# A two-layer decoder on one core: another order of bank uses in a cross attention, and shared units moved among the experts

## What was changed

In the cross attention the extra products take other slots: the four projections now follow each other, the query products form two pairs of slots, two of this turn's value products come later, and the positions product of the routing moves from slot 17 to slot 22. The routing generator has one more place to stop and is advanced over slots 12 to 25; GpSimd's sends shift with it. The sum of the turn's second output comes ahead of the generator's step.

In the mixture four units instead of five come before the experts, with six banks instead of two; the last pair's routing takes its transposes and logits together behind the first piece, and VectorE advances the generator in blocks. The other four units lie beside the experts at three of eight places a turn, in six turns, where three units lay at every place of two turns.

```diff
--- before.py
+++ after.py
@@ -688,7 +688,7 @@
 
     E, GROUPS, TOP, CAP, FACTOR = 64, 8, 8, 256, 2.5
     PLACES = 64 * 256
-    UNITS, BEFORE = B // 4, 5
+    UNITS, BEFORE = B // 4, 4
     PSUM = ["rx", "rl", "rc"]
 
     def __init__(self, k, ctx, gate, ebias):
@@ -832,6 +832,7 @@
         for u in range(2):
             last = dve.max(self.best8[:, u, :], masked[:, u, :])
         link(last)
+        yield
         dve.sem_inc(self.passed, 1)
         for u in range(2):
             last = dve.match_replace(left[:, u, :], self.best8[:, u, :], masked[:, u, :], -3.0e38)
@@ -945,14 +946,14 @@
     WEIGH_AT = {3: (0, 0), 9: (0, 1), 16: (1, 0), 22: (1, 1)}
     Y_AT = {13: 0, 24: 1}
     X_AT = 4
-    P_AT = {5: 0, 7: 1, 11: 2, 12: 3}
-    Q_AT = {14: 0, 15: 1, 19: 2, 21: 3}
-    V0_AT = {17: (0,), 18: (1, 2), 20: (3,), 23: (4,), 25: (5,)}
-    V1_AT = {0: 0, 1: 1, 2: 2, 4: 3, 6: 4, 8: 5}
-    ROUTED_X, ROUTED_L, ROUTED_C = 8, 10, 17
-    CHOOSE_AT = (12, 13, 14, 15, 16, 18, 19, 20)
-    FIRST = 4
-    PACE = [22, 23, 24, 25] + [SLOTS + n for n in range(3, 15)]
+    P_AT = {5: 0, 6: 1, 7: 2, 8: 3}
+    Q_AT = {10: 0, 11: 1, 17: 2, 18: 3}
+    V0_AT = {15: 0, 19: 1, 20: 2, 21: 3, 23: 4, 25: 5}
+    V1_AT = {0: 0, 1: 1, 2: 2, 4: 3, 12: 4, 14: 5}
+    ROUTED_X, ROUTED_L, ROUTED_C = 8, 9, 22
+    CHOOSE_AT = {12: 1, 13: 1, 16: 1, 18: 1, 20: 1, 22: 1, 23: 1, 24: 1, 25: 1}
+    FIRST = 2
+    PACE = [SLOTS + n for n in (1, 2, *range(4, 18))]
     with ExitStack() as ctx:
         def sb(n, shape):
             return ctx.enter_context(nc.sbuf_tensor(f"{name}_{n}", shape, F32))
@@ -981,7 +982,7 @@
         routed = {"rx": ROUTED_X, "rl": ROUTED_L, "rc": ROUTED_C}
         order = [(X_AT, 0, "xT")] + [(n, 1, f"p{j}") for n, j in P_AT.items()]
         order += [(n, 2, f"q{r}.{j}") for n, j in Q_AT.items() for r in range(HT)]
-        order += [(n, 3, f"v0.{m}") for n, ms in V0_AT.items() for m in ms]
+        order += [(n, 3, f"v0.{m}") for n, m in V0_AT.items()]
         led = [name for _, _, name in order]
         order += [(n, 4, name) for n, name in own.items()] + [(n, 5, name) for name, n in routed.items()]
         mr = Ring(k, 6, 2).plan([name for _, _, name in sorted(order)]).ends(TURNS, [*own.values(), *routed])
@@ -1164,8 +1165,7 @@
                         if nxt and n in Q_AT:
                             queries(Q_AT[n], i + 1)
                         if nxt and n in V0_AT:
-                            for m in V0_AT[n]:
-                                values(0, m, i + 1)
+                            values(0, V0_AT[n], i + 1)
                         if this and n in V1_AT:
                             values(1, V1_AT[n], i)
                         if this and n in Y_AT:
@@ -1248,8 +1248,7 @@
                         if nxt and n in Q_AT:
                             move_queries(Q_AT[n], i + 1)
                         if nxt and n in V0_AT:
-                            for m in V0_AT[n]:
-                                move_values(0, m, i + 1)
+                            move_values(0, V0_AT[n], i + 1)
                         if this and n in V1_AT:
                             move_values(1, V1_AT[n], i)
                         if prev and n == ROUTED_X:
@@ -1310,10 +1309,11 @@
                         if this and n == 14:
                             dve.wait_ge(biased, i * 2 + 2)
                             add(0, i)
-                        if prev and n in CHOOSE_AT:
-                            next(choosing, None)
-                    if this:
-                        add(1, i)
+                        if this and n == SLOTS - 1:
+                            add(1, i)
+                        if prev:
+                            for _ in range(CHOOSE_AT.get(n, 0)):
+                                next(choosing, None)
 
                 statistics(0)
                 apply(0)
@@ -2778,9 +2778,10 @@
     Q, E = 8, 64
     TURNS = E // Q
     PIECES, BEFORE, LAST = 4, r.BEFORE, B // 2 - 1
-    BESIDE = -(-PIECES * (UNITS - BEFORE) // Q)
-    ROUTED_X, ROUTED_L, ROUTED_C = 0, 1, 5
-    CHOOSE_AT = {2: 1, 3: 2, 4: 1, 5: 1, 6: 1, 7: 2}
+    BESIDE_AT = (3, 5, 7)
+    BESIDE = -(-PIECES * (UNITS - BEFORE) // len(BESIDE_AT))
+    ROUTED_C = 4
+    CHOOSE_FIRST, CHOOSE_AT = 2, {1: 4, 3: 3}
     NW = 2 * KC * 128 + D
     with ExitStack() as ctx:
         def sb(n, shape, dt=F32):
@@ -2803,8 +2804,10 @@
         added, sums_loaded = [sem(f"added{n}") for n in range(2)], [sem(f"sums_loaded{n}") for n in range(4)]
         y_free, silu_done, passed, summed = sem("y_free"), sem("silu_done"), k.passed, sem("summed")
         names = [f"{a}{t}" for t in range(IT) for a in "gu"] + [f"y{n}" for n in range(NB // 2)]
-        sbanks = Banks(k, 6, 2).plan(names)
-        sbanks.done(UNITS)
+        early_banks = Banks(k, 2, 6).plan(names)
+        early_banks.done(BEFORE)
+        late_banks = Banks(k, 6, 2).plan(names)
+        late_banks.done(UNITS - BEFORE)
         rb = Banks(k, 0, 1).plan_from(LAST, Routing.PSUM)
         rb.done(1)
         xb = Banks(k, 0, 2).plan([f"x{q}" for q in range(Q)])
@@ -2820,8 +2823,14 @@
 
         def beside(n, i):
 
-            q = BEFORE * PIECES + i * Q + n if isinstance(i, int) and i >= 0 else UNITS * PIECES
+            if n not in BESIDE_AT or not isinstance(i, int) or i < 0:
+                return None, None
+            q = BEFORE * PIECES + i * len(BESIDE_AT) + BESIDE_AT.index(n)
             return divmod(q, PIECES) if q < UNITS * PIECES else (None, None)
+
+        def shared_banks(j):
+
+            return (early_banks, j) if j < BEFORE else (late_banks, j - BEFORE)
 
         rows = r.rows.rearrange("(p n) d -> p n d", n=2 * E)
         with nc.Block() as block:
@@ -2836,7 +2845,7 @@
                 r.all_sent(sp)
                 for q in range(6):
                     if q < BEFORE:
-                        sbanks.wait_full(sp, f"u{IT - 1}", q)
+                        early_banks.wait_full(sp, f"u{IT - 1}", q)
                     sp.dma_start(xg[:, q], rows[:, 2 * q:2 * q + 2, :]).then_inc(x_loaded[q], 16)
 
                 def turn(i, this, nxt, first):
@@ -2902,6 +2911,7 @@
             def _(pe):
                 pe.wait_ge(s_loaded, 48)
                 def shared_piece(j, part):
+                    sbanks, t_of = shared_banks(j)
                     if part == 0:
                         if j < BEFORE:
                             pe.wait_ge(x_loaded[j], 16)
@@ -2909,7 +2919,7 @@
                             pe.wait_ge(late_loaded, (UNITS - BEFORE) * 16)
                     if part < IT:
                         for nm, ws in (("g", sg), ("u", su)):
-                            sbanks.wait_free(pe, f"{nm}{part}", j)
+                            sbanks.wait_free(pe, f"{nm}{part}", t_of)
                             for c in range(KC):
                                 last = pe.matmul(sbanks.at(f"{nm}{part}", 128, NB * S),
                                                  ws[:, c, part * 128:(part + 1) * 128], (sx[:, j] if j < UNITS - 1 else x_last)[:, c, :],
@@ -2917,7 +2927,7 @@
                             sbanks.fill_done(last, f"{nm}{part}")
                     else:
                         n = part - IT
-                        sbanks.wait_free(pe, f"y{n}", j, *[f"u{t}" for t in range(IT)])
+                        sbanks.wait_free(pe, f"y{n}", t_of, *[f"u{t}" for t in range(IT)])
                         for b in range(2):
                             for t in range(IT):
                                 s0 = (2 * n + b) * S
@@ -2927,9 +2937,8 @@
 
                 for q in range(BEFORE * PIECES):
                     shared_piece(*divmod(q, PIECES))
-                    if q == ROUTED_X:
+                    if q == 0:
                         r.turn_x(pe, rb, LAST)
-                    if q == ROUTED_L:
                         r.logits(pe, rb, LAST)
                     if q == ROUTED_C:
                         r.positions(pe, rb, LAST)
@@ -2986,17 +2995,16 @@
             @block.scalar
             def _(act):
                 def shared_gate(j, part):
+                    sbanks, t_of = shared_banks(j)
                     if part < IT:
-                        sbanks.wait_full(act, f"g{part}", j)
+                        sbanks.wait_full(act, f"g{part}", t_of)
                         sbanks.move_done(act.activation(s_gated[:, part, :], sbanks.at(f"g{part}", 128, NB * S),
                                                         ACT.Silu), f"g{part}")
 
+                r.move_x(act, rb, LAST)
+                r.exponent(act, rb, LAST)
                 for q in range(BEFORE * PIECES):
                     shared_gate(*divmod(q, PIECES))
-                    if q == ROUTED_X:
-                        r.move_x(act, rb, LAST)
-                    if q == ROUTED_L:
-                        r.exponent(act, rb, LAST)
 
                 def move_x(q, i):
                     xb.wait_full(act, f"x{q}", i)
@@ -3034,21 +3042,24 @@
```

(9 more changed lines are left out.)

## The program it belongs to

```python
def _L1_xattn_ref(q, kv, Wq, Wk, Wv, Wo, bo):      # q (32,100,256), kv (32,361,128), 16 heads of 64
    qh, kh, vh = heads(q @ Wq), heads(kv @ Wk), heads(kv @ Wv)
    attn = softmax(einsum('bhnd,bhmd->bhnm', qh, kh) * scale)
    return merge(einsum('bhnm,bhmd->bhnd', attn, vh)) @ Wo + bo

def _route(x_flat, gate_weight, e_bias):           # 64 experts in 8 groups, 4 groups kept, 8 experts a token
    scores = sigmoid(x_flat @ gate_weight.T);  sfc = scores + e_bias
    group_scores = top_k(sfc.reshape(T, 8, 8), 2)[0].sum(-1)
    gmask = mask of top_k(group_scores, 4)
    _, topk_idx = top_k(where(gmask, sfc, 0), 8)
    topk_w = take(scores, topk_idx);  return topk_idx, topk_w / topk_w.sum(-1) * 2.5

def _moe_forward(...):                             # at most 256 tokens an expert, in order of token
    h = silu(xe @ w1) * (xe @ w3);  ye = h @ w2    # xe (64,256,256), inner width 128
    out = segment_sum(vals * weight, token)
    shared = silu(x @ shared_gate.T) * (x @ shared_up.T) @ shared_down.T      # inner width 256
    return out + shared
```

## Where the time went without the edit

| what | value |
|---|---|
| time, median of 3 runs | 3505.53 us (3504.18 to 3509.81) |
| the profiled execution, its own time | 3534.54 us |
| its span in the trace | 3532.7 us |
| TensorE (PE) busy | 3268.9 us, 93% of the span |
| VectorE (DVE) busy | 1881.3 us, 53% |
| ScalarE (ACT) busy | 1651.1 us, 47% |
| GpSimd (POOL) busy | 783.1 us, 22% |
| mean granted TensorE clock | 0.972 of full speed |

### One profiled run, no edit

The page is one execution under the profiler, slowest core; times in us unless marked ns, Lnnn a source line. Parts: engine busy times, 40 slices in busy tenths (PEclk is TensorE's granted clock), DMA queues, the critical chain, the costliest instruction groups (busy, mean ns, idle before and its releaser), DMA issues. The chain is left out here.

```text
span 3532.7 us, 76494 instructions
## 1 busy us (share of the span) xinstructions
PE 3268.9 (93%) x24554; PEld 2422.2 (69%) x24555; DVE 1881.3 (53%) x5145; ACT 1651.1 (47%) x4616; POOL 783.1 (22%) x854
## 2 busy tenths in 40 slices
PE   8999997999999798999998989999999999979982
PEld 6777775666666565777776767677777776756761
DVE  4555554777777644222224645566556656543333
ACT  4555554666666420222222346666666666621220
POOL 1000000000000000333332110232232232334774
PEclk9999998999999899999999999999999999989996
DMA  8500001200000142111113000110000000114884
GB/s 273 141 0 0 0 0 73 83 11 8 11 10 11 48 131 81 30 31 31 29 21 89 0 3 10 34 31 18 11 15 13 10 14 13 41 49 116 222 208 132
DMA packets 136402, 181.21 MB, mean 51 GB/s; under 512 B 36156, under 2 KB 108601, under 8 KB 135308
## 3 DMA queue, kind: packets, MB, share of 16 engines
q1 hardware_dynamic: 84112, 133.96, 12.4%
q0 software_dynamic: 45760, 26.67, 4.8%
q10 hardware_dynamic: 6460, 19.66, 1.5%
HBM read 116.11 MB, written 103.61 MB: 62 GB/s over the span
## 5 line engine op out<-in xcount | busy, mean ns | idle before, releaser
L1270 DVE TENSOR_REDUCE e_nmx<-PS 128x1 f32<-128x361 f32 x416 | 221.4, 532 | 399.5 <-PE PS L1116 350.2
L1622 ACT ACTIVATE b_p<-PS,b_nmx 100x361 f32<-100x361 f32 x512 | 267.1, 568 | 151.0 <-DVE b_nmx L1704 151.0
L1116 PE MATMUL PS<-e_cT,e_qT 128*128 128x361 f32 x832 | 336.6, 487 | 0.0
L892 POOL DMA_INDIRECT slot_rows<-r_row,r_rows_now x256 | 256.3, 1001 | 360.4 <-DVE e_p L1277 306.6
L1221 ACT ACTIVATE e_pT<-PS 121x384 f32<-121x384 f32 (+1 forms) x416 | 198.7, 478 | 220.1 <-PE PS L1123 210.4
L2637 PE MATMUL PS<-c_wgu,c_tile_xT 128*128 x912 | 291.0, 462 | 1.4 <-ACT c_tile_xT L2692 1.4
L1123 PEld LDWEIGHTS PS<-ident,e_p 128*121 128x121 f32 x1248 | 199.8, 186 | 104.4 <-issue 9.1
L1704 DVE TENSOR_REDUCE b_nmx<-PS 100x1 f32<-100x361 f32 x512 | 243.8, 526 | 47.4 <-PE PS L1468 47.3
L1226 ACT ACTIVATE e_p<-PS,e_nmx 128x361 f32<-128x361 f32 x416 | 232.3, 559 | 36.1 <-DVE e_nmx L1270 36.0
L1475 PEld LDWEIGHTS PS<-ident,b_p 100*121 100x121 f32 x1536 | 188.7, 185 | 62.7 <-ACT b_pT L1606 32.6
L1475 PE MATMUL PS<-ident,b_p 100*121 100x100 f32 x1536 | 223.6, 280 | 8.2 <-ACT b_pT L1606 6.1
(11 more groups left out here) (339 smaller groups left out, 6470.8 us busy)
## 6 DMA issues: line engine op xcount, KB each, us to landing
f_w<-in_f_W SPq DMA_DIRECT2D x64, 384.0 KB
slot_rows<-a_empty SPq DMA_DIRECT2D x1, 21504.0 KB, 65.3
f_xg<-slot_rows SPq DMA_DIRECT2D x64, 336.0 KB
c_wgu<-in_c_GU ACTq DMA_DIRECT2D x8, 1408.0 KB, 16.6
sum<-X SPq DMA_DIRECT2D x2, 3200.0 KB, 57.7
f_sums<-sum SPq DMA_DIRECT2D x16, 400.0 KB
b_cT<-in_ctx_T SPq DMA_DIRECT2D x32, 181.5 KB, 2.3
e_cT<-in_ctx_T SPq DMA_DIRECT2D x32, 181.5 KB, 2.4
```

Of the source, the lines that this page charges most:

```text
L892: pool.indirect_dma_start(out=self.rows, in_=self.row[:, u, :], in_offset=None, out_offset=bass.IndirectOffsetOnAxis(ap=self.rows_now[:, u ...
L1116: sr.fill_done(pe.matmul(sr.at(f"s{m}", ROWS, CTX), qT[:, at:at + ROWS], cT[:, u, 0:CTX], start=True, stop=True), f"s{m}")
L1270: dve.tensor_reduce(nmx[:, m:m + 1], sr.at(f"s{m}", ROWS, CTX), AX.X, ALU.max, negate=True).then_inc(max_ready, 1)
L1622: sr.move_done(act.activation(p[:, g % 2, a, 0:CTX], sr.at(f"s{g}{a}", S, CTX), ACT.Exp, bias=nmx[:, g, a:a + 1]), f"s{g}{a}")
```

## Forecast, written ahead of the run

TensorE was taken to set the pace in the second cross attention and GpSimd's scatters among the experts once TensorE has no shared pieces; 23 + 10 + 10 = 43 us off 3505.5 gave 3462 us, range 3440 to 3488.

## Timing with the edit

The kernel now needs 1.5% less time.

The changed kernel takes 3453.73 us (median of 4, 3452.34 to 3457.27), the kernel before 3507.67 us (median of 4): 54 us less, ratio 0.9845 with a 95% interval of 0.9832 to 0.9859. The prediction was 3462 us, with 3440 to 3488.

What follows compares the result with a forecast made beforehand.

Steps and rivals of the forecast that it cites:

- Two waits of TensorE for banks in the attention should go: Second cross attention: waits for y0's sum, 18.3 us, and the routing's key step, 11.3 us, both go; 26 of 29.6 us counted.
- Less 3 us at the end of the attention: End of the attention stage: the last routing step now follows the last sum, taking 3 us off the 26 counted.
- the experts start about 10 us sooner: Mixture before the experts: routing runs ahead of most shared work and one unit fewer precedes, so experts start 10 us sooner.
- Among the experts 10 us gained: Mixture's experts: faster first experts give about 15 us, the longer stretch with pieces costs about 5, so 10 us gained.
- The slow start that I priced: Start of the experts before the change: only 13 scatters in the first 50 us, against 26 in 50 us without shared pieces.
- The 5 us that I charged for a longer stretch with pieces: Among the experts: the longer stretch with shared pieces costs about 5 us, against about 15 us from faster first experts.
- The sum: Whole kernel: 23 + 10 + 10 = 43 us gained, 3505.5 - 43 = 3462 us.
- An attention term: Second cross attention: 26 us of bank waits removed less 3 us at the stage's end, entered in the sum as 23 us.
- The slower case: Attention waits only move banks, and six turns with pieces run at 4.6 us an expert: 3512 us; slower by over 0.2% 0.04.

## Review

### Why the prediction was right, and which of its terms were not

The main cause of the measured 54 us is that TensorE no longer waits for PSUM banks in the cross attention. With that part of the change alone the kernel took 3468.0 instead of 3508.1 us, 40 us less (30 to 47 by the interval). In the loop over the attention's turns TensorE was idle 31.3 of 881.9 us in the old order and 0.0 of 848.0 in the new one, and the whole stage went from 1046.7 to 1004.7 us. The rest is the placement of the shared pieces among the experts: the mixture's part alone took 3492.2 us, 16 less, and with only the placement changed in the mixture (and the new attention) the kernel took 3452.8 us, the same as the whole change.

- **Two waits of TensorE for banks in the attention should go; of 29.6 us I counted 26.** The mechanism was right and the size too small: 40 us. The wait for the sum of the turn's first output (18.2 us in 15 waits) vanished, and that for the routing's key step fell from 11.2 us in 14 to 1.2 us in one. Smaller waits that I had left out went as well, the largest of them 3.8 us for the banks of value products in 15 places and 2.1 us for the routing's choices in the last turn. And the stage's last turn had paid twice: after the 2.1 us wait TensorE's granted clock was 0.50 over 5 us, that is 1.2 instead of 2.4 GHz, and 48 products took 3.65 us instead of 2.28; in the new order the clock stayed at 1.00. The Trainium skill, TensorE: Matmul & The Clock Gate, Part 1, says that the throttled clock is the default and that activity releases it. The trace agrees: in the old order the clock was back at 0.99 over the 5.3 us of products that ended the stage, and over the last 56.9 us of the changed kernel, in which TensorE has no work, it is 0.50. In the whole attention stage TensorE's idle time fell by 35.2 us and its busy time by 6.8, together 42.0 us.
- **Less 3 us at the end of the attention, where the last routing step now follows the last sum.** It costs 1.0 us: the mixture's first product starts 1.9 us after the last sum instead of 0.9 us. The last turn as a whole became 4.3 us shorter.
- **GpSimd waits 13.1 us for the last pair's routing, so the experts start about 10 us sooner.** This step failed. I took a wait of one execution for the kernel's own. In a run with the old mixture behind the new attention, GpSimd waited 3.0 us at that place and the first expert came 52.5 us after the stage's first product; with the whole change 51.8 us. The gains of 40 us with the attention's part alone and 16 us with the mixture's part alone, nearly all of it among the experts, leave no room for 10 us here. The profile of before had held the warning, and I did not read it: in it ScalarE and VectorE waited for events that no row explains, three of them on ScalarE among the shared units,

```profile
ACT f_s_gated L2991 <- remote: 25.0, 3, 11.6
...
DVE e_nmx L1270 <- remote: 14.4, 2, 9.8
```

  and its own time was 26.9 us above the median that it was meant to explain. No wait of this kind stands in the traces of the changed kernel or of any experiment; where the stalls came from stays open. What sets the start of the experts is GpSimd: it makes 32 sends at 1.3 us each in the stage, and the last of them starts 46 to 47 us after the stage's first product with the old mixture and with the new one. The first expert follows 5 to 6 us later, and TensorE, done with its shared units, waits 0.2 us for the gathered rows in both. A faster routing on VectorE meets that limit at once. A fifth shared unit ahead of the experts was hidden behind the sends in the old order of the work. In the new order it is not: the first expert came after 61.3 us, with a wait of 6.9 us for VectorE, which itself stops for GpSimd, and with slower products behind it.
- **Among the experts 10 us gained.** Right in kind, about 15 in size: first expert to end went from 321.6 us with the old mixture behind the new attention to 306.9 us with the whole change. GpSimd's scatters are the limit; in the first 100 us there were 39 of them with 12 pieces of shared units at every place, 37 with 16 pieces at every place, and 48 with pieces at three places of eight. With 16 pieces dense the kernel took 3472.9 us, 19 more. The slow start that I priced, 13 scatters in 50 us, was read from a stretch that began 9.7 us ahead of the first expert; from the first expert on there were 16 in 50 us. The 5 us that I charged for a longer stretch with pieces did not come: TensorE at full load, 50.00 of 50 us, kept up with 25 to 27 scatters in 50 us. Putting a fourth unit among the experts cost nothing that can be read: 306.9 us against 306.1 with three, where executions of the same mixture lie 2 us apart.
- **The sum.** 23 + 10 + 10 = 43 us was forecast, about 40 + 0 + 15 were found in the parts and 54 in the whole. An attention term that was 17 us too small more than made up for a term of 10 us that was not there at all. That the predicted time came as near as it did is in part luck.
- **The slower case,** waits that move to other banks and pieces that slow the experts, did not occur here, but it is real: with the positions product in its old slot among the new query products, TensorE waited 31.9 us for ScalarE and 18.9 us for VectorE in 14 turns, its products in the loop took 49.8 us more at a granted clock of 0.93, and the kernel took 3554.0 us, 43 more than before. The order of bank uses has to be checked pair by pair.

What stays open is how the 40 us divide between the two large waits, as no run removed one of them without adding another.

### What to carry to other kernels

Where two banks are handed round in program order, list each use with the use two places before it and ask how long its reader takes; a slot of other work between them removes the wait at no cost, and the whole wait comes back as time if that engine is the limit. Side work beside a stage that another engine limits should be spread so thin that the limiting engine never falls behind, from the first element on: the lag of the start is not caught up. Before a single wait of one profile goes into a sum, compare that execution's own time with the median, and look for waits that nothing explains near it.

### What the runs showed of the hardware that was not expected

Short waits of TensorE cost their own length, and some longer ones cost about twice that. Waits of at most 1.2 us left its granted clock at 1.00 over the loop of the old attention, where they come two or three to a turn. With the positions product in its old slot among the new query products, each turn had a wait of 2.28 us and a second of 1.35 us some 3 us later. Behind the first the clock fell to half, stretches of 6 us had 0.59 and 0.84, and the same eight products took 1.70 instead of 0.95 us. So 51 us of waits made the stage 102 us longer than that of the change. A wait of 6.9 us ahead of the experts was followed by the half clock as well, and there 16 products took 5.53 us, where the same products took 3.67 further on.

The length of a wait alone is not shown to decide it. A wait of 2.14 us in the last turn of the old attention had the half clock behind it, while one of 2.00 us at the start of the changed kernel's mixture left it at 1.00, and no run varied the length of one wait by itself.
